# Routed tokens sorted by expert into 16 tiles through DRAM, in place of eight dense expert passes, in a scan and mixture-of-experts block on one core

## The edit

Each chunk's 512 tokens take two experts each, 1024 rows. The rows are ranked by expert: a mark per taken expert, counted by nine small matmuls with a triangle and a matrix of ones, then arithmetic on VectorE, gives each row a place in 16 tiles of 128 rows, where each tile has rows of one expert only. GpSimd scatters the rows to DRAM with eight indirect transfers, SyncE loads them back in four batches of four tiles, each with the weights of the tiles' experts, read from DRAM by an expert number loaded into a register. Each batch is turned, multiplied up, passed through Gelu, multiplied down and stored to DRAM; GpSimd gathers each token's two rows one round later with eight indirect transfers, and they are weighed, gated and added there. The shared expert stays dense. So the pipeline has one stage more, `moe`, and one round more. The steps at which the other products, the exponentials and the layer norms stand are dealt anew: one long product stands behind the turns at each step, and the exponentials are spread over twelve places instead of nine. `HBUF` goes from 3 to 2.

```diff
-UP_AT = (1, 2, 3, 6, 7, 8, 11, 12, 13)
-DECAYS_AT = [(15, 1, 1, 0, 9), (0, 1, 0, 9, 17), (1, 1, 0, 17, 19), (5, 1, 0, 19, 26), (6, 1, 0, 26, N),
-             (8, 0, 1, 0, 7), (9, 0, 1, 7, 17), (10, 0, 1, 17, 28), (11, 0, 1, 28, N)]
-EXP_TABLE_AT = (5, 8, 15)
+HBUF = 2
+BATCHES, PER = 4, 4
+SLOTS = BATCHES * PER * P
+UPS = [(2, SHARED), (8, 0), (9, 1), (12, 2), (13, 3)]
+DECAYS_AT = [(0, 1, 0, 0, 4), (1, 1, 0, 4, 12), (2, 1, 0, 12, 14), (4, 1, 0, 14, 19), (5, 1, 0, 19, 23), (6, 1, 0, 23, N),
+             (7, 0, 1, 0, 6), (8, 0, 1, 6, 10), (10, 0, 1, 10, 15), (11, 0, 1, 15, 22), (12, 0, 1, 22, 26), (14, 0, 1, 26, N)]
+EXP_TABLE_AT = (4, 10, 14)
 WORK = [
+    (0, "a", "prep", "turn_next"), (0, "b", "prep", "xc"),
+    (1, "a", "prep", "xc_next"), (1, "b", "moe", "down3"),
+    (2, "a", "post", "turn_y"),
+    (3, "a", "scan", "c1"), (3, "b", "prep", "z"),
+    (4, "b", "prep", "dt"),
+    (5, "a", "scan", "dtx1"), (5, "b", "post", "proj"),
+    (6, "b", "prep", "b"),
+    (7, "a", "ffn", "turnx0"), (7, "b", "ffn", "down4"),
+    (8, "a", "ffn", "turnx1"),
+    (10, "a", "prep", "c0"), (10, "b", "ffn", "down0"),
+    (11, "a", "ffn", "turnx2"), (11, "b", "ffn", "down1"),
+    (12, "a", "ffn", "turnx3"),
+    (13, "a", "prep", "dtx0"),
+    (14, "a", "post", "turn2"), (14, "b", "ffn", "down2"),
+    (15, "a", "norm", "turn"), (15, "b", "post", "logits"),
 ]
+LAG = {"norm": -2, "prep": -1, "scan": 0, "post": 1, "ffn": 2, "moe": 3}
...
 # SyncE
+            def load_weights(m, q):
+                if m < 2 and q >= 1:
+                    sp.wait_ge(work_full, work_count(f"down{m + 2}", q + 1 + m))
+                if m >= 2:
+                    sp.wait_ge(work_full, work_count(f"down{m - 2}", q + 2))
+                for u in range(PER):
+                    s = m * PER + u
+                    e = sp.value_load(expert[0:1, q % 2, s:s + 1], min_val=0, max_val=E - 1)
+                    sp.dma_start(w_batch[:, m % 2, u, :],
+                                 w_ffn[bass.ds(e + 1, 1)].rearrange("o p f -> (o p) f")).then_inc(w_loaded[m % 2], 16)
...
+                if moe:
+                    store_slots(2, c - 3)
+                    store_slots(3, c - 3)
+                if ffn:
+                    q = c - 2
+                    sp.wait_ge(expert_done, q + 1)
+                    load_weights(0, q)
+                    load_weights(1, q)
+                    sp.wait_ge(scattered, GATHERS * (q + 1))
+                    for m in range(BATCHES):
+                        load_slots(m, q)
+                    load_weights(2, q)
...
+                if ffn:
+                    store_slots(0, c - 2)
+                    load_weights(3, c - 2)
+                    store_slots(1, c - 2)
...
 # GpSimd
+                    if k == 3 and ffn:
+                        pool.wait_ge(h2_step, 2 * (q + 1))
+                        pool.wait_ge(place_done, q + 1)
...
+                        for i in range(TAKES):
+                            for j in range(NT):
+                                nc.gpsimd.indirect_dma_start(
+                                    slots_in[q % 2][:, :],
+                                    bass.IndirectOffsetOnAxis(ap=place[:, q % 2, i * NT + j:i * NT + j + 1], axis=0),
+                                    h2[:, j, :], None).then_inc(scattered, 16)
+                    if k == 5 and moe:
+                        pool.wait_ge(yo_stored[0], 32 * (q + 1))
+                        pool.wait_ge(yo_stored[1], 32 * (q + 1))
...
+                                nc.gpsimd.indirect_dma_start(
+                                    yg[:, i, j, :], None, slots_out[q % 2][:, :],
+                                    bass.IndirectOffsetOnAxis(ap=place[:, q % 2, i * NT + j:i * NT + j + 1], axis=0))\
+                                  .then_inc(gathered, 16)
-                    for e in range(1, EX):
-                        if ffn and read_at(e)[0] == k:
...
-                            nc.gpsimd.tensor_tensor(acc[:, :, :], acc[:, :, :],
-                                                    scaled[:, e % 2, :].rearrange("p (j d) -> p j d", j=NT),
-                                                    ALU.add).then_inc(acc_step, 1)
...
 # ScalarE
+            def keep_slots(m, c):
+                full(f"turnx{m}", c)
...
+                nc.scalar.activation(xg_t[:, :], work[:, :], ACT.Copy).then_inc(work_read, 1)
+            def keep_down(m, c):            # batches 0, 1 and 3; VectorE keeps batch 2
+                full(f"down{m}", c)
...
+                nc.scalar.activation(yo[:, m % 2, :, :].rearrange("p u d -> p (u d)"), work[:, :],
+                                     ACT.Copy).then_inc(work_read, 1)
...
 # VectorE: between the multiplication and the clip of a scan step
+                    if k == 1 and ffn:
+                        mark_taken(c - 2)
+                    if k == 2 and ffn:
+                        take_counts(c - 2)
+                    if k == 3 and ffn:
+                        rank(c - 2)
+                    if k == 4 and ffn:
+                        find_experts(c - 2)
...
+                    if k == 8 and ffn:
+                        full(f"down{SHARED}", c)
...
+                        nc.vector.tensor_tensor(base[:, q % 2, :, :], work[:, :].rearrange("p (j d) -> p j d", d=D),
+                                                gate_b[:, :, :].broadcast_to([P, NT, D]), ALU.mult).then_inc(base_step, 1)
...
 # TensorE
+            def count_places(c):
...
+                nc.tensor.matmul(up_ps[1][:, 0:width], tri[:, :], marks, start=True, stop=True)
+                for g in range(1, TAKES * NT + 1):
+                    last = nc.tensor.matmul(up_ps[1][:, g * E:width], ones[:, :], marks[:, 0:width - g * E],
+                                            start=False, stop=True, skip_group_check=True)
...
+            def up(m, c):
...
+                    pe.wait_ge(work_read, work_count(f"turnx{m}", c))
+                    pe.wait_ge(w_loaded[m % 2], 16 * PER * (2 * q + m // 2 + 1))
                 for f in range(FT):
...
+                        for u in range(PER):
+                            last = nc.tensor.matmul(up_ps[f][:, u * P:(u + 1) * P], w_batch[:, m % 2, u, f * P:(f + 1) * P],
+                                                    xg_t[:, u * P:(u + 1) * P], start=True, stop=True)
```

More of the change, by code:

```diff
@@ L81 @@
+STAGES = ("norm", "prep", "scan", "post", "ffn", "moe")
+LAG = {"norm": -2, "prep": -1, "scan": 0, "post": 1, "ffn": 2, "moe": 3}
 USES = {s: sum(u[2] == s for u in WORK) for s in STAGES}
[L82 to L89, removed]
+ROUNDS = range(-2, CH + 3)
 def active(stage, c):
-    return not isinstance(c, int) or 0 <= c - LAG[stage] < CH
+    return 0 <= c - LAG[stage] < CH
@@ L97, in work_before @@
 def work_before(c):
-    if isinstance(c, int):
-        return sum(USES[s] * min(max(c - LAG[s], 0), CH) for s in STAGES)
-    return c * sum(USES.values()) - sum(USES[s] * LAG[s] for s in STAGES)
+    return sum(USES[s] * min(max(c - LAG[s], 0), CH) for s in STAGES)
 def work_count(name, c):
@@ L111, in work_count, with up_place, up_of, down_round @@
     raise KeyError(name)
-def macros(eng, body, loop_to=LOOP_TO):
-    for c in range(-2, CH + 2):
+def up_place(m, c):
+    return len(UPS) * (c - LAG["ffn"]) + [batch for _, batch in UPS].index(m)
+def up_of(n):
+    return UPS[n % len(UPS)][1], n // len(UPS) + LAG["ffn"]
+def down_round(m, c):
+    return c + (m == 3)
+def macros(body):
+    for c in ROUNDS:
         body(c)
 def adaln_block(nc, x, in_w, in_b, conv_w, conv_b, a_log, b_w, b_b, c_w, c_b, dt_w, dt_b, out_w, out_b,
-                ln_g, ln_beta, wg, wu, wd, c_t, wmod, out):
+                ln_g, ln_beta, wg, w_ffn, c_t, wmod, out, slots_in, slots_out):
     ctx = ExitStack()
@@ L215, in adaln_block @@
         rt = sb("rt", [P, 4, NT])
-        pick = sb("pick", [P, 2, NT, E])
-        cw = sb("cw", [P, NT, E])
+        hot = sb("hot", [P, TAKES * NT + 1, E], BF16)
+        tri = sb("tri", [P, P], BF16)
+        ones = sb("ones", [P, P], BF16)
+        counts = sb("counts", [P, TAKES * NT + 1, E])
+        limits = sb("limits", [P, E + 1, E, PER], BF16)
+        over = sb("over", [P, E + 1, E, PER], BF16)
+        ends = sb("ends", [P, E + 1])
+        starts = sb("starts", [P, TAKES * NT, E])
+        place_f = sb("place_f", [P, TAKES * NT])
+        place = sb("place", [P, 2, TAKES * NT], U32)
+        beyond = sb("beyond", [P, BATCHES * PER, E])
+        iota_s = sb("iota_s", [P, BATCHES * PER, 1])
+        expert_f = sb("expert_f", [P, BATCHES * PER])
+        expert = sb("expert", [P, 2, BATCHES * PER], U32)
+        shares = sb("shares", [P, 2, TAKES, NT])
+        xg = sb("xg", [P, 2, PER, D])
+        xg_t = sb("xg_t", [P, PER * P])
+        yo = sb("yo", [P, 2, PER, D])
+        yg = sb("yg", [P, TAKES, NT, D])
+        base = sb("base", [P, 2, NT, D])
         hid = sb("hid", [P, HBUF, FT, TOK])
@@ new lines, in load_slots, with store_slots @@
+            def load_slots(m, q):
```

(136 more changed lines are left out.)

523 lines of the change are left out of this document (285 added, 238 removed), and 9 rows, old and new, of the table WORK.

## The computation

```python
# first block, after a layer norm, a scale and a shift; xs, z, dt, B, C come from small products
def step(state, inp):
    x_t, dt_t, B_t, C_t = inp
    A_bar = jnp.exp(dt_t[:, :, None] * A[None])
    B_bar = dt_t[:, :, None] * B_t[:, None, :]
    state = jnp.clip(state * A_bar + B_bar * x_t[:, :, None], -10.0, 10.0)
    return (state, jnp.einsum('bn,bdn->bd', C_t, state))
y = ys * silu(z);  out = y @ out_w.T + out_b + residual      # then a layer norm, a gate, and + x
# second block, after another layer norm, scale and shift (xt: tokens x 128)
probs = softmax(xt @ Wg);  topv, topi = top_k(probs, 2);  topv = topv / topv.sum(-1)
cw = zeros((T, E)).at[arange(T)[:, None], topi].set(topv)
h = gelu(einsum('td,edf->tef', xt, Wu))                      # E = 8 experts, F = 256
moe = einsum('ted,te->td', einsum('tef,efd->ted', h, Wd), cw)
shared = gelu(xt @ W1) @ W2
x = x + gb * (shared + moe)
```

## Where the time went without the edit

| | before |
|---|---|
| time, median of 3 runs | 1408.19 us (1402.85 to 2544.13) |
| the profiled execution: time, span | 1407.21 us, 1405.1 us |
| TensorE matmul, busy | 1311.9 us (93%) |
| VectorE, busy | 980.3 us (70%) |
| ScalarE, busy | 825.3 us (59%) |
| GpSimd, busy | 723.0 us (51%) |
| chain that ended last, by engine | TensorE 85%, VectorE 6%, ScalarE 5%, issue 2%, GpSimd 1% |
| DMA | 18.48 MB, mean 13 GB/s |

### Its profile

One profiled execution on the slowest core, in us unless ns is written; L12 is line 12 of the kernel. 1 busy time (PEld: TensorE's weight loads), 2 busy tenths in 40 slices (PEclk: granted clock), 3 DMA queues, 4 the chain that ended last, 5 costly groups with the idle time before them and its releaser, 6 DMA issues.

```text
span 1405.1 us, 34910 instructions
## 1 busy us (share of the span) xinstructions
PE 1311.9 (93%) x13972; PEld 980.2 (70%) x13972; DVE 980.3 (70%) x2372; ACT 825.3 (59%) x1667; POOL 723.0 (51%) x619
## 2 busy tenths in 40 slices
PE   2489899999999999999999999999999999999986
PEld 1267677778677777767777777767777776777655
DVE  3287877777777777777777777777777777777531
ACT  2773647556756756576765656676575557661332
POOL 2634354626466563637557363646646364623353
PEclk9999989999999999999999999999999999999999
DMA  3000000000000000000000000000000000000000
GB/s 113 16 1 10 9 9 9 17 2 17 9 9 17 10 17 2 19 7 16 10 9 18 9 17 2 17 9 9 17 9 18 2 9 9 9 9 9 9 8 8
DMA packets 31457, 18.48 MB, mean 13 GB/s; under 512 B 4800, under 2 KB 30912, under 8 KB 31040
## 3 DMA queue, kind: packets, MB, share of 16 engines
q1 hardware_dynamic: 30000, 15.58, 3.9%
q10 hardware_dynamic: 1296, 0.68, 0.2%
HBM read 12.05 MB, written 4.19 MB: 12 GB/s over the span
## 4 chain that ended last, share of the span: by engine, by line
PE 85%; DVE 6%; ACT 5%; issue 2%; POOL 1%; DMA 0%; ACTq 0%; DVEq 0%; POOLq 0%
PE work L1034 19%; PE up_ps L1047 18%; PE scan_ps L934 15%; PE scan_ps L954 15%; PE y_ps L973 9%; PE work L980 3%; DVE state L733 2%; DVE scan_ps L724 2%; ACT decay L538 1%; PE work L1009 1%; PE work L1019 1%; ACT L626 1%; PE work L1002 1%; PE work L1026 1%; PE work L1012 1%
## 5 line engine op out<-in xcount | busy, mean ns | idle before, releaser
L538 ACT ACTIVATE decay<-dt,neg_a 128x256 f32<-128x256 f32 x1024 | 418.5, 496 | 2.8 <-DVE dt L817 2.4
L724 DVE TENSOR_TENSOR scan_ps<-scan_ps,state 128x512 f32<-128x512 f32 x512 | 331.4, 692 | 111.5 <-PE scan_ps L934 110.8
L491 POOL TENSOR_TENSOR acc<-acc,scaled 128x512 f32<-128x512 f32 x128 | 163.1, 1274 | 435.6 <-DVE scaled L748 432.1
L733 DVE TENSOR_SCALAR state<-scan_ps 128x512 f32<-128x512 f32 x512 | 330.0, 686 | 61.8 <-PE scan_ps L954 61.7
L548 ACT ACTIVATE hid<-up_ps 128x512 f32<-128x512 f32 x288 | 168.9, 597 | 337.6 <-PE up_ps L1047 336.5
L934 PEld LDWEIGHTS scan_ps<-ident,decay 128*128 128x128 f32 x2048 | 236.5, 144 | 96.4 <-issue 55.0
L934 PE MATMUL scan_ps<-ident,decay 128*128 128x128 f32 x2048 | 284.6, 280 | 16.2 <-ACT decay L538 10.4
L1034 PE MATMUL work<-wd_sb,hid 128*128 128x128 f32 x2304 | 282.5, 276 | 4.6 <-DVE scaled L748 3.9
L1047 PE MATMUL up_ps<-h_t,wu_sb 128*128 128x512 f32 x576 | 277.8, 606 | 2.9 <-ACT hid L548 2.9
L1034 PEld LDWEIGHTS work<-wd_sb,hid 128*128 128x128 f32 x2304 | 269.5, 192 | 12.2 <-issue 5.5
L954 PE MATMUL scan_ps<-dtx_tok,b_rows 32*128 32x128 f32 x4096 | 233.8, 298 | 19.5 <-DVE scan_ps L724 18.9
(11 more groups left out here) (118 smaller groups left out, 1028.9 us busy)
## 6 DMA issues: line engine op xcount, KB each, us to landing
x_in<-in_x SPq DMA_DIRECT2D x64, 64.0 KB, 2.0
x_res<-in_x SPq DMA_DIRECT2D x64, 64.0 KB, 2.1
out_y<-acc SPq DMA_DIRECT2D x64, 64.0 KB, 1.8
wu_sb<-in_wu SPq DMA_DIRECT2D x1, 1152.0 KB, 6.6
wd_sb<-in_wd SPq DMA_DIRECT2D x1, 1152.0 KB, 8.9
hid<-in_wmod ACTq DMA_DIRECT2D x1, 384.0 KB, 4.8
x_in<-in_x SPq DMA_DIRECT2D x16, 16.0 KB, 1.8
in_w_sb<-in_in_w SPq DMA_DIRECT2D x1, 128.0 KB, 2.3
```

The lines of the kernel that those rows point to most:

```text
L491: nc.gpsimd.tensor_tensor(acc[:, :, :], acc[:, :, :], scaled[:, e % 2, :].rearrange("p (j d) -> p j d", j=NT), ALU.add).then_inc(acc_step, 1)
L538: nc.scalar.activation(decay[:, groups, n, :], dt[:, tokens].rearrange("p (g b) -> p g b", b=BQ), ACT.Exp, scale=neg_a[:, n:n + 1]).then_i ...
L724: nc.vector.tensor_tensor(half_of(i), half_of(i), rows_of_state(k + 1, i), ALU.mult).then_inc(decayed, 1)
L733: nc.vector.tensor_scalar(rows_of_state(k, i), half_of(i), -CLIP, CLIP, ALU.max, ALU.min).then_inc(state_done, 1)
```

## Forecast, written ahead of the run

The prediction took TensorE to bound the kernel, at about 80.5 us a round. Fourteen rounds 6.5 us shorter save 91 us, the end adds about 20: 1408 - 91 + 20 = 1337 us, between 1270 and 1435.

## On the chip

Change in run time: +8.4%.

The changed kernel takes 1521.45 us (median of 4 runs, 1518.56 to 1526.9) beside 1405.52 us for the kernel before: the ratio is 1.0837, 95% interval 1.0788 to 1.0886. It is slower by 8.4%. (One execution of the kernel before took 2544.13 us, far outside the rest; the ratio leaves it out.) The profiled execution has a span of 1518.0 us, 113 us more than the 1405.1 us of before.

The account below looks back on a forecast made before the run.

Parts of the forecast that it names:

- they were to save 91 us: Fourteen rounds carrying scan and feed-forward: each 6.5 us shorter, 80.5 us to 74, 91 us less in all.
- 11 us less TensorE work, a floor near 69 us a round: TensorE per round: 29 us of dense expert passes leave, 17 us of sorted passes and some 0.7 us counting come.
- I estimate 5 us of new stalls a round: Rounds with scan and feed-forward: 5 us of new stalls on the 69 us floor, giving 74 us a round.
- the late weights: Each round: 4 MB of weights, about 24 us; two of four loads wait for a buffer, barely two steps before use.
- VectorE's new arithmetic inside the scan: Each round: routing arithmetic joins the scan's chain on VectorE, with only one long product a step to hide its work.
- About 20 us more at the end: After the last scan: one extra round of store, gather and weighing adds about 20 us.
- The strongest way to slower: Ranking, eight scatters, reload and turn miss four steps, late weights stall TensorE: over 9 us a round, about 1450 us; slower 0.23.

## Looking back

### Why the prediction was wrong

The prediction was 1337 us, between 1270 and 1435; 1521 us were measured. Below, "the fourteen rounds" are those that carry the scan and the feed-forward stage together, "the start" is what lies ahead of them and "the end" what lies behind the last scan.

**The main cause.** New stalls, and the lower clock behind them, take more out of the fourteen rounds than the shorter TensorE work gives: a round takes 82.9 us where it took 80.0. And at the end, where no scan covers it, the chain of transfers stands bare. Of the 113 us by which the traces differ, 61.6 lie in the end, 40.9 in the fourteen rounds and 10.5 in the start. Measured against the forecast, which was 184 us too low, the rounds are the larger part: they were to save 91 us, so 132 us of the miss are theirs; 42 are the end's and 10 the start's.

The largest single stall is a wait of VectorE, 4.2 us in thirteen of the rounds: it may not write the new `dt` before the last exponentials that read the old one, and the clip of the scan stands behind this write. With nine of the exponentials made one round earlier, in step 15, the kernel took 1450 us in place of 1521. Leaving out the loads of weights for batches 2 and 3 took it to 1466, both together to 1392. With the wait for the scatter left out too it was 1385, and with the first rows loaded ahead of the weights besides, 1346.

**"11 us less TensorE work, a floor near 69 us a round": right.** TensorE's busy time in the fourteen rounds fell from 1104 us to 965 in the run in which most of the waits were taken out, 10 us a round, still partly at the lower clock. A down product of a sorted batch takes 1.95 us, like a dense one.

**"I estimate 5 us of new stalls a round": this is the step that failed first.** A round came to 82.9 us, some 14 over that floor, not 5. The parts, each by the round it gave back when taken away: the wait for exponentials 4.5 us, the late weights 3.1, the way of the rows to the first turn 2.2. The last went only when both the wait for the scatter and the place behind the weights in SyncE's queue were taken away; the scatter's wait alone gave nothing. 73.0 us are left, 4 over the floor, with stalls of 0.2 to 2.3 us, most of them for VectorE.

The prediction saw the late weights, which wait for a buffer until a down product ends, and VectorE's new arithmetic inside the scan (1.5 us at step 1). It put nothing down for the wait on the exponentials. That stall comes mainly from the write of `dt`: measured from the same instruction of step 5, the exponentials that it waits for end 0.9 us later than before, while the write moved from step 7, behind the clip, to step 6, ahead of it, and could start at 3.4 us instead of 13.1. The experiment moved the exponentials; the write was left where it stands, so this share of the two moves is read from the traces and wasn't tried.

**What a stall costs behind itself wasn't reckoned.** In one round, after the 4.5 us in which TensorE stood idle for this clip its granted clock was 0.63 for 11.7 us, and after an idle 2.85 us for weights 0.54 for 6.5 us; a product of 1.95 us took 3.75. The long stall was followed by slow instructions each time, the one for weights (2.2 us in the mean) in seven of fourteen rounds. Over the rounds the clock fell from 1.00 to 0.92. With the nine exponentials made earlier it was 0.96. With the weight loads left out it stayed at 0.92: the longest stall remained, and the 1.5 us of step 1 were followed by a slow product more often, in seven of twelve rounds and not five.

**"About 20 us more at the end": 61.6 us.** This is the second term that was mis-sized. Without a scan to cover it, the way from the ranking through eight scatters, DRAM and reload to the first turn is waited for in each of two rounds, 16.2 and 15.7 us of idle TensorE; the last round with its store, gather and weighing takes 24 us from the end of the last down product on, where it took 8 before. By length these are 48 of the 61.6 us; the clock is 0.68 there (0.95 before), so that fewer products take nearly as much TensorE time, 68.5 us for 70.6. The changed kernel's TensorE in the two rounds, and then the last of the chain:

```profile
1389.79 1.09 PE L1213 MATMUL work<-ident,xg 128*128 128x128 f32 x4 [16.18 <-DMA xg<-slots_in]
...
1452.69 1.09 PE L1213 MATMUL work<-ident,xg 128*128 128x128 f32 x4 [15.69 <-DMA xg<-slots_in]
...
1492.13 2.05 PE L1274 MATMUL work<-w_batch,hid 128*128 128x128 f32 x16 [0.78 <-DVE yo L1041]
```

```profile
1494.85 2.99 DMA slots_out<-yo
...
1498.56 0.98 POOL yg L543
...
1507.35 2.53 DMA yg<-slots_out,place
...
1511.85 1.26 POOL yg L617
```

The scatter alone isn't the whole of that wait: with rows loaded without waiting for it, the two idle times were still 14.7 and 13.9 us, because SyncE's expert numbers and weight loads stand ahead of the rows. With the rows ahead of them as well, TensorE no longer stood idle for the rows in one of the two rounds and 1.0 us in the other; yet the end fell only from 139.0 us (without the late weights) by 7 and then 10 more, to 121.6, since waits for weights (3.6 and 3.2 us) and for GpSimd (7.9 us) came out instead. So not all of the 32 us of idle time were there to be gained, and 33 us over the 88.7 of before are left, about 16 of them the last store, gather and weighing.

**The start, which the prediction left as it was: 10.5 us more.** With the nine exponentials made earlier 9.3 of them were gone, so most of it is the same wait.

**"The strongest way to slower": right in kind, wrong in its chain and in its sum.** It asked for over 9 us of stalls a round from a late scatter and late weights, and 1450 us. By the prediction's own floor and end, 9 us a round would still give about 1393 us, and 1450 takes 13. The stalls came, some 14 us, but the largest was the wait for exponentials; the rows came late too, and this was hidden behind that wait until it was gone. Of the 71 us over 1450, the end and the start make 52.

### What to carry to other kernels

When a table of steps is dealt anew, go through each buffer that has a single copy: who reads the old value last, at which step, and what stands behind its next writer in that engine's order. Where a write to such a buffer is moved ahead of the work that others wait for, its wait becomes theirs. A stall on an engine that otherwise never rests can cost a stretch at the lower clock besides its own length: here it did after each idle 4.5 us and after half of the waits of some 2 us, so read more than one round before pricing it. Work that is moved to DRAM and back was largely covered under the scan here (2.2 us a round) and bare where the pipeline ran empty (16 us a round); reckon the last rounds by the length of the chain, not by the work in it, and count the issuing queue as a path of its own.

### What the runs showed of the hardware

An indirect transfer of 128 rows of 512 bytes occupies GpSimd for about 0.95 us (median 0.96 to scatter and 0.94 to gather, at most 1.21), with 0.30 us before the next, so eight take some 10 us. Here are two of the changed kernel, GpSimd in order of time:

```profile
729.33 0.96 POOL L530 DMA_INDIRECT slots_in<-h,place  x1 [0.30 <-issue]
730.60 0.95 POOL L530 DMA_INDIRECT slots_in<-h,place  x1 [0.30 <-issue]
```

A weight load whose address hangs on a number loaded into a register takes about 1.0 us of SyncE's time: eight of them stood from 726.48 to 734.86 us in a round of the changed kernel, 8.4 us.

The cast by which VectorE begins to mark the taken experts, 128 x 8 numbers, took 0.16 us in each of 14 rounds before and 0.17 to 1.0 us (median 0.83) after; it stands in step 1 now, where GpSimd works at the convolution. In one round it ends with a GpSimd instruction, as VectorE and GpSimd of the changed kernel show:

```profile
710.20 1.04 POOL L508 TENSOR_TENSOR cv<-xc,conv_w_sb 128x512 f32<-128x512 f32 x1 [1.58 <-ACT xc L709]
710.42 0.84 DVE L1056 CAST top_f<-top_i 128x8 f32<-128x8 uint32 x1
```

The Trainium skill, page "SBUF — State Buffer", section "SBUF: two separate sides", says that some VectorE operations and GpSimd share a pair of ports, which one of them holds for a whole instruction while the other is blocked. That the cast waits for this is argued from these two ends, 711.24 and 711.26 us, and wasn't tried.
